# Two steps instead of three are given to TensorE one at a time at the start of the main loop

## The chip, the cores and the metric

The kernel runs on all 8 cores of one Trainium2 chip, each with its own share of the batch. The metric is the device time in microseconds of the slowest core. Cores 0 to 3 lie on one die, cores 4 to 7 on the other.

## The reference

Each of 2048 samples looks up 32 rows of 64 numbers in 32 tables. For each of the 496 pairs of rows a matrix of 64 x 64 stands between them; the 496 results and 16 further numbers go through a network of three layers.

```python
e = jnp.stack([tbl_0[ids[:, 0]], ..., tbl_31[ids[:, 31]]], axis=1)   # 2048 x 32 x 64
idx_i, idx_j = np.triu_indices(32, k=1)
left = jnp.einsum('bpd,pde->bpe', e[:, idx_i, :], W)                 # W: 496 x 64 x 64
z = jnp.sum(left * e[:, idx_j, :], axis=-1)                          # 2048 x 496
h = jnp.concatenate([z, dense_ctx], axis=1)
h = jnp.maximum(h @ W_top1 + b_top1, 0.0)                            # 512 -> 512
h = jnp.maximum(h @ W_top2 + b_top2, 0.0)                            # 512 -> 256
y = h @ W_top3                                                       # 256 -> 1
```

## The kernel before

Each core has 256 samples, in two tiles of 128 (`TB`). All is in float32.

**Gather and turn.** SyncE issues the loads of ids and weights; GpSimd issues 64 indirect DMAs, one for each table and tile (line 262). As two tables have arrived, TensorE turns their rows (line 384) into PSUM and ScalarE copies them to `x` (line 281), so that `x` has the 64 numbers of a row along the partitions. TensorE waits for the last of these 32 copies (line 385) before the main loop.

**Main loop.** `STEPS` has 62 steps, 30 "flat" and 32 "tall". They alternate nearly throughout: step 0 is flat, 1 tall, 2 flat, 3 tall, and so on.

- A flat step multiplies turned rows with weights so that the samples lie along the partitions (`left_flat`, line 409; four matmul records of 512 columns). VectorE multiplies the result by the untouched rows (`multiply_flat`, line 343) into a tile of `flat`, of which there are four. ScalarE adds up 9 of its 16 pairs (line 288); GpSimd halves the other 7 twice (lines 271, 274), and VectorE ends their sums three steps later (`end_sums`, line 358).
- A tall step has the weights as the stationary side, so that the samples lie along the columns (`left_tall`, line 422; eight matmul records of 256 columns). VectorE multiplies by `x` (`multiply_tall`, line 351) into one of six tiles of `tall`, and TensorE itself sums over the partitions, two steps together (`sum_tall`, line 435).

**Order around the change.** The engines run in the order of the program. The results of the matmuls go to `left` in PSUM, which has three slots (`NLEFT`); step k uses slot k modulo 3. After the last matmul of a step TensorE raises `left_done`; VectorE waits for it at line 361, multiplies, and raises `prod_ready`. Ahead of each step TensorE waits (lines 461 to 464):

```python
if k < CAREFUL and k:
    pe.wait_ge(prod_ready, k)
elif k >= NLEFT:
    pe.wait_ge(prod_ready, slot_free(k))
```

`slot_free(k)` is k - 2 up to the last step, so step k may overwrite its slot once the product of step k - 3 is done. For k below `CAREFUL` the wait is for the product of the step directly before. `CAREFUL` (line 109) is used nowhere else.

**After the loop.** Sums are turned and go through the three layers (lines 454, 496, 500, 502), and the result is stored.

Of the kernel before, what the change touches and what calls it, by code (L numbers as in the profile page):

```python
# [105 lines left out]

TURN = 2

CAREFUL = 3
H1_SLOT = (NSTEP - 4) % NLEFT  # L110


# [26 lines left out]
def build():  # L139
# [14 lines left out]
    with ExitStack() as ctx:  # L154
# [221 lines left out]
        def _(pe):  # L376
# [83 lines left out]
            for k in range(NSTEP):  # L460
                if k < CAREFUL and k:
                    pe.wait_ge(prod_ready, k)
# [89 lines left out]
```

## Time and profile before

| | us |
|---|---|
| median of 3 runs | 195.6 |
| the three runs | 194.69, 195.6, 196.59 |
| the profiled execution | 194.41 |
| its span, slowest core | 192.8 |
| its fastest core | 186.2 |

| engine | busy us | share of the span |
|---|---|---|
| TensorE matmuls | 108.3 | 56% |
| VectorE | 77.7 | 40% |
| ScalarE | 80.7 | 42% |
| GpSimd | 94.0 | 49% |

The span goes from the first to the last instruction of a core. The shares are averages over a stage of gathering, up to about 86 us, in which TensorE and VectorE do little, and the main loop, in which they are busy nearly throughout. Each core's first step of the main loop begins when its own last rows have been turned, at 84 to 87 us. The page of the profile is that of core 7.

### The profile page before, as it was taken

Reading aid. Unit: us, or ns where it says so; the run is one execution under the profiler, and the core shown is the slowest. Engines: PE = TensorE matmul, PEld = TensorE weight load, DVE = VectorE, ACT = ScalarE, POOL = GpSimd, SP = SyncE. Lnnn points to the kernel's source line nnn. Section 1 sums busy time; section 2 is a strip of 40 time slices with the busy share of each in tenths; the row PEclk is TensorE's granted clock in tenths of the full one; section 3 lists DMA queues with packets and bytes.
Section 4 is the critical chain, followed back from the end, with each engine's and each line's share of the span. In section 5 each row is a group of like instructions: output and inputs, shape, how many; then the busy total and the mean of one; then the engine's idle time right before and its main releaser. Section 6 shows DMA issues by size and latency. Waiting matters only on the chain.

```text
span 192.8 us, 3080 instructions; the slowest of 8 cores (186.2 to 192.8 us)
## 1 busy us (share of the span) xinstructions
PE 108.3 (56%) x856; PEld 67.0 (35%) x856; DVE 77.7 (40%) x95; ACT 80.7 (42%) x581; POOL 94.0 (49%) x133
## 2 busy tenths in 40 slices
PE   0001211221111111154059999999889999998995
PEld 0000100110000000012035554555657777786682
DVE  0000000000000000002039999999969999988011
ACT  0031111111111111104007989999996999974111
POOL 4777777777777777602004444444434444431000
PEclk9999999999999999999999999999999999999999
DMA  4999999711111111100000000000000000000000
GB/s 92 297 289 315 326 332 294 270 28 27 27 26 26 27 26 27 26 6 0 0 0 3 0 0 7 0 0 5 0 0 3 3 0 3 7 0 3 0 0 0
DMA packets 5506, 12.04 MB, mean 62 GB/s; under 512 B 2161, under 2 KB 2162, under 8 KB 5362
## 3 DMA queue, kind: packets, MB, share of 16 engines
q1 hardware_dynamic: 3442, 9.76, 15.7%
q0 software_dynamic: 2048, 2.10, 5.0%
q8 instruction: 7, 0.11, 0.2%
q14 instruction: 9, 0.07, 0.1%
HBM read 11.85 MB, written 0.00 MB: 61 GB/s over the span
## 4 chain that ended last, share of the span: by engine, by line
another core or an unknown queue 49%; PE 35%; issue 7%; DVE 7%; DVEq 0%; ACT 0%; ACTq 0%
PE left L422 11%; PE left L409 9%; PE sum_ps L435 6%; PE left L454 4%; DVE tall L351 3%; DVE flat L343 3%; PE left L402 2%; PE left L496 2%; DVE z L358 1%; PE x_ps L449 0%; PE left L500 0%; ACT h2T L311 0%; PE left L502 0%; ACT y_sb L313 0%
## 5 line engine op out<-in xcount | busy, mean ns | idle before, releaser
L288 ACT ACTIVATE flat<-flat 128x64 f32<-128x64 f32 x270 | 64.9, 242 | 23.7 <-DVE flat L343 23.7
L343 DVE TENSOR_TENSOR flat<-left,rows 128x1024 f32<-128x1024 f32 x30 | 36.4, 1214 | 90.9 <-remote 88.2
L262 POOL DMA_INDIRECT rows<-tbl,ids_sb x64 | 60.6, 946 | 18.5 <-issue 17.0
L384 PE MATMUL x_ps<-ident,rows 128*128 128x128 f32 x32 | 14.3, 446 | 69.2 <-DMA rows<-tbl,ids_sb 53.8
L288 ACT ACTIVATION_READ_ACCUMULATOR flat<-flat 128x1 f32 x270 | 50.4, 187 | 0.0
L271 POOL TENSOR_TENSOR flat<-flat 128x224 f32<-128x224 f32 x30 | 19.8, 660 | 56.3 <-DVE flat L343 56.3
L351 DVE TENSOR_TENSOR tall<-left,x 128x1024 f32<-128x1024 f32 x32 | 38.9, 1215 | 10.9 <-remote 7.6
L422 PE MATMUL left<-x,w 64*128 64x256 f32 x256 | 36.8, 408 | 4.0 <-DVE flat L343 3.4
L409 PE MATMUL left<-w,x 64*128 64x512 f32 (+2 forms) x192 | 32.3, 447 | 7.6 <-DVE tall L351 6.8
L281 ACT ACTIVATE x<-x_ps 128x128 f32<-128x128 f32 x32 | 8.9, 277 | 61.0 <-PE x_ps L384 34.9
L384 PEld LDWEIGHTS x_ps<-ident,rows 128*128 128x128 f32 x32 | 5.8, 182 | 77.4 <-issue 77.4
L422 PEld LDWEIGHTS left<-x,w 64*128 64x128 f32 x256 | 24.5, 195 | 18.1 <-issue 16.7
L409 PEld LDWEIGHTS left<-w,x 64*128 64x128 f32 x192 | 16.6, 194 | 12.9 <-issue 12.0
L435 PE MATMUL sum_ps<-tall,picks 128*32 128x256 f32 x256 | 16.9, 385 | 0.0
L274 POOL TENSOR_TENSOR flat<-flat 128x112 f32<-128x112 f32 x30 | 12.7, 423 | 4.6 <-POOL flat L271 0.5
L435 PEld LDWEIGHTS sum_ps<-tall,picks 128*32 128x32 f32 x256 | 6.8, 109 | 9.9 <-issue 6.6
L358 DVE TENSOR_REDUCE z<-flat 128x7 f32<-128x112 f32 x30 | 7.7, 257 | 0.0
L454 PE MATMUL left<-zT,w_sb 128*128 128x256 f32 x32 | 7.4, 386 | 0.0
L281 ACT ACT_TABLE_LOAD x1 | 1.3, 1283 | 12.7 <-issue 12.7
L454 PEld LDWEIGHTS left<-zT,w_sb 128*128 128x128 f32 x32 | 5.9, 190 | 1.5 <-issue 0.7
L371 DVE TENSOR_SCALAR h1T<-left,b_sb 128x256 f32<-128x256 f32 x2 | 0.9, 478 | 7.9 <-PE left L454 7.9
L402 PEld LDWEIGHTS left<-w_own_sb,x 64*128 64x128 f32 x64 | 3.9, 188 | 0.1
(26 smaller groups left out, 18.1 us busy)
## 6 DMA issues: line engine op xcount, KB each, us to landing
w<-w_cross SPq DMA_DIRECT2D x15, 512.0 KB, 6.3
rows<-tbl,ids_sb POOLq DMA_INDIRECT x64
w_sb<-w SPq DMA_DIRECT2D x1, 1024.0 KB
w_sb<-w SPq DMA_DIRECT2D x1, 512.0 KB
w_own_sb<-w_own SPq DMA_DIRECT2D x1, 256.0 KB
ids_sb<-ids SPq DMA_DIRECT2D x1, 32.0 KB, 1.7
z<-dense SPq DMA_DIRECT2D x1, 16.0 KB
w_sb<-w SPq DMA_DIRECT2D x1, 1.0 KB
```

The lines of the kernel that those rows point to most:

```text
L262: pool.indirect_dma_start(rows[:, t, f, :], None, tables[f], bass.IndirectOffsetOnAxis(ap=ids[:, t, f:f + 1], axis=0),).then_inc(rows_load ...
L271: nc.gpsimd.tensor_tensor(pairs[:, :, 0:D // 2], pairs[:, :, 0:D // 2], pairs[:, :, D // 2:D], ALU.add).then_inc(halved, 1)
L274: nc.gpsimd.tensor_tensor(pairs[:, :, 0:D // 4], pairs[:, :, 0:D // 4], pairs[:, :, D // 4:D // 2], ALU.add).then_inc(quartered, 1)
L281: nc.scalar.activation(x[:, m, t, :], x_ps[:, i % K1, :], ACT.Copy).then_inc(x_ready, 1)
L288: last = nc.scalar.activation(pair, pair, ACT.Copy, accum_out=z[:, t, c, at + r:at + r + 1])
L343: nc.vector.tensor_tensor(out, factors, right, ALU.mult).then_inc(prod_ready, 1)
L351: nc.vector.tensor_tensor(tall[:, n % NTALLS, :].rearrange("p (h c) -> p h c", h=2), left[:, slot(k), :, :], right.unsqueeze(1).broadcast_ ...
L384: nc.tensor.transpose(x_ps[:, i % K1, :], pair, ident[:, :]).then_inc(x_in_psum, 1)
L409: last = nc.tensor.matmul(at[:, h, col:col + 2 * n * D], x[halves(h), m, t, :], w[halves(h), c, col:col + 2 * n * D], start=True, stop=True)
L422: last = nc.tensor.matmul(left[:, slot(k), h, u * ROWS:(u + 1) * ROWS], w[halves(h), i, col:col + P], x[halves(h), m, :, :].rearrange("p t ...
L435: last = nc.tensor.matmul(sum_ps[32 * g:32 * (g + 1), :, :].rearrange("p t n -> p (t n)"), picks[:, 30 - 2 * s:62 - 2 * s], tall[:, i % NT ...
L454: got = nc.tensor.matmul(h1_ps[:, q, :], w1[:, c, q * P:(q + 1) * P], zT[:, c, :, :].rearrange("p t n -> p (t n)"), start=first and q % 2 ...
```

## The change

`CAREFUL` is 2 instead of 3. At k = 1 TensorE still waits for the product of step 0. At k = 2 neither branch applies any more, so no wait on `prod_ready` stands ahead of step 2. From k = 3 on nothing changes.

```diff
 TURN = 2
 
-CAREFUL = 3
+CAREFUL = 2
 H1_SLOT = (NSTEP - 4) % NLEFT
```

## Rows read from the trace of the kernel before

**Rows 1.** Spans by core: from first to last instruction, and the mean granted clock.
```profile
core 0: 188.7 us, clock 1.000
...
core 5: 192.8 us, clock 1.000
core 6: 190.7 us, clock 1.000
core 7: 192.8 us, clock 1.000
```

**Rows 2.** Timeline, core 7, TensorE: start, duration, instruction, count, idle time before and releaser.
```profile
89.64 2.08 PE L422 MATMUL left<-x,w 64*128 64x256 f32 x8 [3.36 <-DVE flat L343]
98.37 2.08 PE L409 MATMUL left<-w,x 64*128 64x512 f32 x4 [6.66 <-DVE tall L351]
100.21 1.95 PE L422 MATMUL left<-x,w 64*128 64x256 f32 x8
101.92 1.13 PE L409 MATMUL left<-w,x 64*128 64x512 f32 x4
```

**Rows 3.** Timeline, core 7, VectorE: products of steps 0 to 5.
```profile
88.16 1.23 DVE L343 TENSOR_TENSOR flat<-left,rows 128x1024 f32<-128x1024 f32 x1 [88.16 <-remote]
97.00 1.23 DVE L351 TENSOR_TENSOR tall<-left,x 128x1024 f32<-128x1024 f32 x1 [7.62 <-remote]
100.56 1.23 DVE L343 TENSOR_TENSOR flat<-left,rows 128x1024 f32<-128x1024 f32 x1 [2.33 <-PE left L409]
102.27 1.22 DVE L351 TENSOR_TENSOR tall<-left,x 128x1024 f32<-128x1024 f32 x1 [0.48 <-PE left L422]
...
103.58 1.21 DVE L343 TENSOR_TENSOR flat<-left,rows 128x1024 f32<-128x1024 f32 x1
104.72 1.21 DVE L351 TENSOR_TENSOR tall<-left,x 128x1024 f32<-128x1024 f32 x1
```

**Rows 4.** Timeline, core 0, TensorE: steps 1 to 5.
```profile
90.19 2.08 PE L422 MATMUL left<-x,w 64*128 64x256 f32 x8 [1.59 <-DVE flat L343]
93.75 2.08 PE L409 MATMUL left<-w,x 64*128 64x512 f32 x4 [1.48 <-DVE tall L351]
95.58 1.95 PE L422 MATMUL left<-x,w 64*128 64x256 f32 x8
97.29 1.81 PE L409 MATMUL left<-w,x 64*128 64x512 f32 x4
98.92 1.04 PE L422 MATMUL left<-x,w 64*128 64x256 f32 x8
```

**Rows 5.** Timeline, core 0, VectorE: products of steps 1 to 4.
```profile
92.37 1.23 DVE L351 TENSOR_TENSOR tall<-left,x 128x1024 f32<-128x1024 f32 x1 [2.44 <-PE left L422]
95.93 1.23 DVE L343 TENSOR_TENSOR flat<-left,rows 128x1024 f32<-128x1024 f32 x1 [2.33 <-PE left L409]
97.64 1.22 DVE L351 TENSOR_TENSOR tall<-left,x 128x1024 f32<-128x1024 f32 x1 [0.48 <-PE left L422]
...
99.21 1.23 DVE L343 TENSOR_TENSOR flat<-left,rows 128x1024 f32<-128x1024 f32 x1 [0.18 <-PE left L409]
```

**Rows 6.** Timelines of VectorE, cores 4, 5 and 6: the product of step 1.
```profile
93.66 1.23 DVE L351 TENSOR_TENSOR tall<-left,x 128x1024 f32<-128x1024 f32 x1 [3.83 <-PE left L422]
...
96.95 1.23 DVE L351 TENSOR_TENSOR tall<-left,x 128x1024 f32<-128x1024 f32 x1 [6.89 <-remote]
...
93.88 1.23 DVE L351 TENSOR_TENSOR tall<-left,x 128x1024 f32<-128x1024 f32 x1 [3.92 <-PE left L422]
```

**Rows 7.** Busy time by stretch, core 7: length, then each engine with instructions.
```profile
core 7: us, PE busy (x) PEld busy (x) DVE busy (x) ACT busy (x) POOL busy (x), PEclk, DMA share, GB/s
...
106.00:126.00 20.00, 19.82 (x164) 10.52 (x163) 19.80 (x26) 18.18 (x147) 8.85 (x17) 1.00 0.01 2
```

**Rows 8.** Timeline of VectorE, core 6: the product of step 4.
```profile
100.85 1.23 DVE L343 TENSOR_TENSOR flat<-left,rows 128x1024 f32<-128x1024 f32 x1 [0.31 <-PE left L409]
```

**Rows 9.** The page, core 7: granted clock in 40 slices, tenths of full speed.
```profile
PEclk9999999999999999999999999999999999999999
```

## The prediction

> **What bounds the kernel now.** I began with spans by core [rows 1]. The slowest core is core 7 with 192.8 us, core 5 equals it, core 6 needs 190.7 and core 0 only 188.7. All run the same program, so the question is where core 7 loses 4.1 us.
>
> The reader then follows the first steps of the main loop on core 7, TensorE beside VectorE [rows 2, 3]. Line 409 is a flat step's multiplication by weights, line 422 a tall one's, and lines 343 and 351 are VectorE's products of them. Step 1's matmuls begin at 89.64, and its product at 97.00. Step 2's matmuls wait for that product (6.66 us of idle time, released by line 351) and begin at 98.37. Steps 3 and 4 follow at 100.21 and 101.92 without a wait for a product. This wait of step 2 is the one that the change takes away.
>
> Core 0 shows the same steps undisturbed [rows 4, 5]. Its step 1 goes from matmul start 90.19 to product start 92.37, so 2.18 us pass; core 7 needs 97.00 - 89.64 = 7.36 us for the same. Product 1 on core 7 is thus 5.18 us late. The releaser is given as "remote", with no cause that the profile shows. On cores 4, 5 and 6 the same product starts at 93.66, 96.95 and 93.88 after 3.83, 6.89 and 3.92 us of idle time, against 2.44 on core 0 [rows 5, 6]. Cores 5 and 7 set the end of the kernel through this late product.
>
> Behind the first steps VectorE is the bound. Between 106 and 126 us it is busy for 19.80 of 20.00 us, TensorE for 19.82 and ScalarE for 18.18 [rows 7]; two steps cost it 1.14 + 1.31 = 2.45 us (103.58 to 104.72, and 102.27 to 103.58, the latter with a short reduction in it) [rows 3]. From the product of step 4 to the end is a fixed tail: 192.8 - 103.58 = 89.22 us on core 7, 188.7 - 99.21 = 89.49 on core 0, 190.7 - 100.85 = 89.85 on core 6 [rows 1, 3, 5, 8]. So a gain at step 4's product is a gain at the end, give or take half a microsecond.
>
> **The change, part by part.** It removes one wait of TensorE, at k = 2, and moves no instruction and no DMA. Step 2's matmuls no longer wait for product 1, but only for step 1's matmuls to pass. At k = 1 the wait for product 0 stays. At k = 3 the wait for product 0 is met already; at k = 4 TensorE needs product 1, whose slot it overwrites. What was queued behind the removed wait is steps 2 and 3; both come forward together.
>
> *Undisturbed core* (core 0). A flat step follows a tall one after 97.29 - 95.58 = 1.71 us, and a tall one a flat one after 95.58 - 93.75 = 1.83 [rows 4]. New step 2: 90.19 + 1.71 = 91.90 in place of 93.75, 1.85 earlier; step 3 at 93.73, step 4 at 95.44, each 1.85 earlier. Product 1 is done by 92.37 + 1.23, ahead of step 4. Products follow their matmuls by 2.18 (93.75 to 95.93) and 2.06 us (95.58 to 97.64) [rows 4, 5], so product 3 starts at 95.79. If step 4's matmuls are fast by then, product 4 starts 1.31 behind product 3, at 97.10 in place of 99.21: 2.11 earlier. The gain is 1.85 to 2.1 us here.
>
> *Core 7.* Step 1 is not moved, so its product stays at 97.00, if what is late arrives at the same moment. TensorE now uses the wait: step 2 at 89.64 + 1.71 = 91.35, step 3 at 93.18, done by 95.2. Products 2 and 3 find their matmuls done and follow back to back, at 97.00 + 1.14 = 98.14 and 99.28, in place of 100.56 and 102.27. Step 4's matmuls can begin 1.37 us after product 1 starts (97.00 to 98.37, as step 2's do now), so at 98.37. What follows depends on TensorE's clock.
>
> The durations show two levels: four flat matmuls take 2.08 us early and 1.13 at 101.92 [rows 2], eight tall ones 1.95 and then 1.04 [rows 4]; those are the levels 1.2 and 2.4 GHz, even though the page's row of the granted clock reads 9 throughout [rows 9]. On core 7 the clock rose about 3.6 us after TensorE began to work without pause at 98.37. In the new order it works without pause from 89.64 to 95.2 and then pauses until 98.37.
>
> - If it is at the upper level at 98.37, step 4 takes 1.1 us, and product 4 is bound by VectorE: 99.28 + 1.31 = 100.59 in place of 103.58, 2.99 earlier.
> - If it is at the lower level, it repeats today's pattern from 98.37: steps at 98.37, 100.21 and 101.92, products at 100.55, 102.27 and 103.58. These are then products 4, 5 and 6 in place of 2, 3 and 4. Product 5 was at 104.72, so the gain is 2.45.
>
> The Trainium skill (TensorE: Matmul & The Clock Gate, "Why this matters for your kernels") advises against idle gaps between bursts of matmuls, as the clock can return to its lower level. By that rule the sum would be 2.45; without it 2.99. No row of this trace shows a pause of that kind behind a fast stretch.
>
> I take 2.8 us, nearer the upper bound, as TensorE has worked through 5.6 us without pause by then, more than the 3.6 behind which the clock rose today. The removed wait instruction itself costs nothing: its engine stands idle there. The cover for TensorE's early work is VectorE's idle time; where that is absent the gain falls to the 1.85 of core 0. Core 6 gains about 2.4 us (product 2 at 93.88 + 1.14 = 95.02 for 97.44, a product start 3.56 behind product 1 as on core 0) and ends near 188.3; core 7 remains the slowest, at 190.0.
>
> The profiled execution took 194.41 us, with a span of 192.8, so 1.6 lie around the span; it would be 191.6. The median of the runs is 195.6, 1.2 above the profiled one; 195.6 - 2.8 = 192.8. All three timed runs are at 194.69 or more. A run without late products would be near 188.7 + 1.6 = 190.3, so something of this size recurs in each run.
>
> **Rivals.**
> - *Each early product is late by its own amount.* If signals from TensorE are slow in this stretch, rather than held to one moment, those of steps 2 and 3 can be 5.18 us late also. Step 3's matmuls would normally let product 3 start at 93.18 + 2.06 = 95.24, so it would start at 100.42, and product 4 at 101.73, 1.85 earlier than today: 193.7. For it: products 0 and 1 of core 7 are both late (0 less so). Against: products 2 and 3 follow today with 2.33 and 0.48 us of idle time as on core 0.
> - *The lateness goes away.* Cores 5 and 7 show it where all engines stand idle. If TensorE's work keeps it from happening, core 0 type cores set the end: 188.7 - 1.85 + 1.6, and 1.2 for the median, 189.7; a part of it gives 191. For it: it occurs only in the pauses that the one-at-a-time order makes. Against: it hits step 1, and the pause behind step 1's matmuls begins before steps 2 and 3 could have changed VectorE's state.
> - *The lateness comes once more (the other side).* Denser work at the start of the loop brings a further late product, behind product 1. With 5.18 us more on product 2, it starts at 98.14 + 5.18 = 103.3 in place of 100.56: 2.8 us later, 198.4. The case decides once the new lateness exceeds the 2.8 us won, and shows as slower by 1% from 4.8 us. For it: nothing shows what causes the lateness, and it follows the first heavy work. Against: today steps 2 to 4 are as dense as the new ones, and nothing is late there.
> - *No effect at the end.* If a later wait swallowed the gain the time stays 195.6. The equal tails on cores whose step 4 lies 4.4 us apart speak against it; it gets 3 in 100.
>
> **How the numbers follow.** Chances: forecast 0.50, own lateness 0.18, goes away 0.13, once more 0.16, no effect 0.03. About 1% (2.0 us) is what a measurement of this kernel can tell from no change; the three runs span 1.9. Faster by over 1% means below 193.6. The forecast lies 0.8 below that, so 0.37 of its 0.50 count as faster; 0.05 of the own lateness and 0.12 of the lateness gone do too, 0.54 in all. Slower by over 1% is above 197.6: 0.13 of the once-more case. The rest, 0.33, is within 1%. The range goes from 190.6, with most of the going-away case, to 196.2, with half of the once-more case outside. The forecast's own range is 192.0 to 194.0.
>
> **What would show it.** Right: on every core step 2's matmuls start 1.7 us behind step 1's, with no idle time released by line 351; on core 7 products 2 and 3 stand 1.14 us apart behind product 1, and product 4 about 3.6 behind it, not 6.6; the tail stays near 89.3. Wrong: idle time with a "remote" releaser ahead of products 2 to 4; product 1 itself at another moment; step 4 to 6 at 2 us each after a pause; or a tail over 90 us.

## The result and the profile after

The changed kernel takes 193.31 us at the median of 4 runs (193.1 to 193.94). Its ratio to the kernel before is 0.9897, with a 95% interval of 0.9861 to 0.9933: some 2.0 us or 1.0% faster. The whole interval lies below 1, so the gain is clear of the noise, though small. The forecast was 192.8 us. (One of the four executions of the kernel before, at 207.39 us, was disturbed and is left out of the ratio.)

Spans by core of the changed kernel, which answer to [rows 1]:

```profile
core 0: 186.3 us, clock 1.000
core 1: 191.7 us, clock 0.982
...
core 3: 190.3 us, clock 1.000
...
core 5: 183.1 us, clock 1.000
```

"Late" is said below of the two cores of a chip on which product 1 starts at about 97 us. They are now 1 and 3, on the other die. That is no effect of the change: in each of the four series of experiments the late cores are two of one die, and the same two for the kernel before and for its variants. So the rows of a late core are to be compared with a late core, core 1 or 3 of after with core 7 of before.

Timeline of VectorE, core 1 of the changed kernel, which answers to [rows 3]:

```profile
88.67 1.23 DVE L343 TENSOR_TENSOR flat<-left,rows 128x1024 f32<-128x1024 f32 x1 [88.67 <-remote]
96.74 1.23 DVE L351 TENSOR_TENSOR tall<-left,x 128x1024 f32<-128x1024 f32 x1 [6.85 <-remote]
97.88 1.22 DVE L343 TENSOR_TENSOR flat<-left,rows 128x1024 f32<-128x1024 f32 x1
99.01 1.22 DVE L351 TENSOR_TENSOR tall<-left,x 128x1024 f32<-128x1024 f32 x1
...
100.32 1.22 DVE L343 TENSOR_TENSOR flat<-left,rows 128x1024 f32<-128x1024 f32 x1
102.00 1.22 DVE L351 TENSOR_TENSOR tall<-left,x 128x1024 f32<-128x1024 f32 x1 [0.47 <-PE left L422]
...
103.71 1.23 DVE L343 TENSOR_TENSOR flat<-left,rows 128x1024 f32<-128x1024 f32 x1 [0.31 <-PE left L409]
105.97 1.23 DVE L351 TENSOR_TENSOR tall<-left,x 128x1024 f32<-128x1024 f32 x1 [1.03 <-PE left L422]
```

Product 1 is as late as before. Products 2, 3 and 4 follow it without idle time, product 4 at 3.58 us behind it (100.32 - 96.74) where it was 6.58 [rows 3]. But then products 5, 6 and 7 wait for TensorE.

Timeline of TensorE on the same core, which answers to [rows 2], and the busy time by stretch behind it (the third number from the right end is the granted clock; columns as in [rows 7]):

```profile
90.14 2.08 PE L422 MATMUL left<-x,w 64*128 64x256 f32 x8 [4.01 <-DVE flat L343]
91.98 1.91 PE L409 MATMUL left<-w,x 64*128 64x512 f32 x4
93.69 1.06 PE L422 MATMUL left<-x,w 64*128 64x256 f32 x8
98.11 2.08 PE L409 MATMUL left<-w,x 64*128 64x512 f32 x4 [3.36 <-DVE tall L351]
99.95 1.95 PE L422 MATMUL left<-x,w 64*128 64x256 f32 x8
101.65 1.95 PE L409 MATMUL left<-w,x 64*128 64x512 f32 x4
103.53 1.25 PE L435 MATMUL sum_ps<-tall,picks 128*32 128x256 f32 x16
```

```profile
92.00:98.00 6.00, 2.75 (x14) 1.37 (x10) 1.26 (x2) 0.24 (x3) 0.00 (x0) 0.93 0.00 0
98.00:102.00 4.00, 3.89 (x14) 2.69 (x16) 3.53 (x4) 2.63 (x21) 1.40 (x3) 0.50 0.01 4
```

Step 2 stands 1.84 us behind step 1, with no wait for product 1. TensorE came to its upper clock in step 3 (eight matmuls in 1.06 us) and paused for 3.36 us. Behind the pause the granted clock is 0.50, which is the level of 1.2 GHz, and steps 4, 5 and 6 take 2.08, 1.95 and 1.95 us.

Core 3 of the same execution is the other case. Step 3 still took 1.95 us there, so the clock had not yet risen; the pause was shorter, 1.82 us, and behind it the clock was at its upper level (TensorE, then VectorE):

```profile
95.04 1.95 PE L422 MATMUL left<-x,w 64*128 64x256 f32 x8
98.81 1.13 PE L409 MATMUL left<-w,x 64*128 64x512 f32 x4 [1.82 <-DVE tall L351]
99.94 1.13 PE L422 MATMUL left<-x,w 64*128 64x256 f32 x8
```

```profile
97.43 1.23 DVE L351 TENSOR_TENSOR tall<-left,x 128x1024 f32<-128x1024 f32 x1 [6.19 <-PE left L422]
...
101.01 1.22 DVE L343 TENSOR_TENSOR flat<-left,rows 128x1024 f32<-128x1024 f32 x1
102.14 1.21 DVE L351 TENSOR_TENSOR tall<-left,x 128x1024 f32<-128x1024 f32 x1
```

What matters can be put into one number for a late core: from the start of product 1 to the end of the span.

| kernel, late core | product 1 at | end minus product 1 | against before |
|---|---|---|---|
| before, core 7 | 97.00 | 192.8 - 97.00 = 95.80 | |
| changed, core 3 (upper clock behind the pause) | 97.43 | 190.3 - 97.43 = 92.87 | -2.93 |
| changed, core 1 (clock falls in the pause) | 96.74 | 191.7 - 96.74 = 94.96 | -0.84 |

The other profiled executions in which step 1 alone is held back and product 1 is late fall into the same groups. On late cores whose mean granted clock was 1.0, from product 1 to the end are 92.82 to 92.88 us (five cores of the versions with spare matmuls below). At 0.991 they are 93.79 and 93.97. At 0.982 they are 94.73 to 95.00 (three more cores with the changed order of steps).

The last column is not the gain of the median. The profiled execution before, at 194.41 us, was 1.2 below the median of 195.6; the profiled one of the changed kernel, at 193.25, is at its median. 0.84 us on core 1 and that 1.2 together are the 2.0 of the ratio. The kernel before varies here too: on its eight cores from product 1 to the end are 95.80 to 96.82 us, and core 7 has the least.

### The profile page after: what moved, and what is told of

It is laid out like the page before. It is cut to its first block, busy times and chain, and to the rows that moved or that the text cites. A ratio compares the mean times of both kernels' runs of the same rounds, so it can differ in the third digit from the quotient of the medians.

```text
span 191.7 us, 3079 instructions; the slowest of 8 cores (183.1 to 191.7 us)
## 1 busy us (share of the span) xinstructions
PE 109.9 (57%) x856; PEld 67.7 (35%) x856; DVE 77.8 (41%) x95; ACT 80.7 (42%) x581; POOL 94.0 (49%) x133
## 4 chain that ended last, share of the span: by engine, by line
another core or an unknown queue 49%; PE 34%; issue 7%; DVE 7%; DVEq 0%; ACT 0%; ACTq 0%
PE left L422 11%; PE left L409 9%; PE sum_ps L435 6%; PE left L454 4%; DVE tall L351 3%; DVE flat L343 3%; PE left L402 2%; PE left L496 2%; DVE z L358 1%; PE x_ps L449 0%; PE left L500 0%; ACT h2T L311 0%; PE left L502 0%; ACT y_sb L313 0%
## 5 line engine op out<-in xcount | busy, mean ns | idle before, releaser
L409 PE MATMUL left<-w,x 64*128 64x512 f32 (+2 forms) x192 | 34.0, 464 | 4.3 <-DVE tall L351 3.5
L409 PEld LDWEIGHTS left<-w,x 64*128 64x128 f32 x192 | 17.1, 198 | 9.2 <-issue 8.1
```

The costliest lines, as they stand in the source:

```text
L409: last = nc.tensor.matmul(at[:, h, col:col + 2 * n * D], x[halves(h), m, t, :], w[halves(h), c, col:col + 2 * n * D], start=True, stop=True)
```

## The experiments

### More and fewer steps one at a time

**No step one at a time.**

```diff
-CAREFUL = 2
+CAREFUL = 1
```

> No step is given one at a time: the wait of step 1 for the product of step 0 goes too. Theory A (the late products of the first steps arrive at a fixed moment of the span, about 97 us on the late cores): product 1 stays near 96.5 to 97.5 us on the two late cores, the time stays within 0.5% of the changed kernel (193.3 us). Theory B (each product that VectorE waits for with nothing else going on is late by an amount of its own): with signals 0 and 1 given together one wait is saved, product 1 stands 1.1 to 1.7 us behind product 0 on all cores, product 0 as late as before (88.7 to 90), so the slowest core gains some 7 us and the time is near 187.

Measured: 193.54 us at the median of 6 runs (193.37 to 193.64), beside 195.18 for the kernel before in the same series. VectorE, then TensorE, core 1:

```profile
88.94 1.23 DVE L343 TENSOR_TENSOR flat<-left,rows 128x1024 f32<-128x1024 f32 x1 [88.94 <-PE left L422]
97.06 1.23 DVE L351 TENSOR_TENSOR tall<-left,x 128x1024 f32<-128x1024 f32 x1 [6.89 <-remote]
```

```profile
85.91 1.95 PE L422 MATMUL left<-x,w 64*128 64x256 f32 x8
87.62 1.95 PE L409 MATMUL left<-w,x 64*128 64x512 f32 x4
...
98.43 2.08 PE L409 MATMUL left<-w,x 64*128 64x512 f32 x4 [6.99 <-DVE tall L351]
```

Step 1's matmuls start 4.2 us earlier than in the changed kernel, and product 1 still comes at 97.06. On core 3 product 1 stands at 97.50. Both, and the time, are as theory A expected, and B falls: the signal of step 1 arrives near 97, however early the work is done. On core 5, where nothing is late, product 1 moves from 90.04 to 87.92, and the core's span from 183.1 to 180.8. On the late cores the clock falls here too (0.973 to 0.982 in every run). No interval of the ratio was worked out, so the two medians are only set side by side.

**One more step one at a time.**

```diff
-CAREFUL = 2
+CAREFUL = 4
```

> The other way: steps 1, 2 and 3 are each given only after the product before (the changed kernel does it for step 1, the kernel before for steps 1 and 2). On the late core product 1 stays near 97, product 2 3.56 and product 3 7.1 us behind it, against 5.27 in the kernel before: the time is 1.8 to 2.5 us above the kernel before, ratio 1.009 to 1.013. If the first steps did not carry through to the end, it would be 1.00.

Measured: 197.76 us, ratio to the kernel before 1.0119 (1.0096 to 1.0142), inside what was expected. VectorE, core 7:

```profile
97.41 1.22 DVE L351 TENSOR_TENSOR tall<-left,x 128x1024 f32<-128x1024 f32 x1 [6.91 <-remote]
100.96 1.23 DVE L343 TENSOR_TENSOR flat<-left,rows 128x1024 f32<-128x1024 f32 x1 [2.33 <-PE left L409]
104.52 1.23 DVE L351 TENSOR_TENSOR tall<-left,x 128x1024 f32<-128x1024 f32 x1 [2.33 <-PE left L422]
...
106.22 1.23 DVE L343 TENSOR_TENSOR flat<-left,rows 128x1024 f32<-128x1024 f32 x1 [0.31 <-PE left L409]
```

Products 1, 2 and 3 are 3.56 us apart. Product 4 starts 106.22 - 97.41 = 8.81 us behind product 1, 2.2 later than the 6.58 of the kernel before [rows 3]. From product 1 to the end are 196.8 - 97.41 = 99.39 us, 3.6 more than on core 7 of the kernel before; the rest arises behind product 4, where steps 4 and 5 still take 1.94 us each. This profiled execution was the slowest of the four (198.34 us); at the medians the difference is 2.5 us. What happens to the first steps is carried to the end.

**The changed kernel once more**, in another series.

> The changed kernel itself, timed in the company of the others of this series. Theory C (TensorE's signals are held until near 97 on two cores of one die): 193.3 us again, ratio to the kernel before 0.988 to 0.992; product 1 near 97 on the two late cores, product 4 3.6 us behind it. If the gain hung on the chip of the first comparison, the ratio would be 0.995 or more.

Measured: 193.64 us, ratio 0.9905 (0.988 to 0.993). Product 1 stands at 97.17 and 97.00 on the late cores, and product 4 3.58 us behind it on both. The granted clock of both late cores was 0.982 or 0.991 in all six executions, and in the first comparison at least one late core had 0.982 in each of four. So the clock falls in every one of these ten executions of the changed kernel, on at least one late core; in the profiled execution of the kernel before all cores stand at 1.0.

### Whose signal is late

**Witnesses.** GpSimd and ScalarE wait for step 1's matmuls as well.

```diff
...
                                             ALU.add).then_inc(quartered, 1)
+                    if k == 0:
+                        for b in range(10):
+                            nc.gpsimd.memset(beat[:, 64 * b:64 * (b + 1)], 0.0)
+                        pool.wait_ge(left_done, 2)
+                        nc.gpsimd.memset(seen_by_pool[:, :], 0.0)
...
                     add_up(k)
+                if k == 0:
+                    act.wait_ge(left_done, 2)
+                    nc.scalar.activation(seen_by_act[:, :], ident[:, 0:64], ACT.Copy)
```

> Added to the changed kernel: after the halvings of step 0 GpSimd writes ten small tiles, then waits for the signal of step 1's matmuls and writes one more; ScalarE waits for the same signal behind its sums of step 0 and copies a small tile. If TensorE's signal itself is late (theory C), all three engines see it at one late moment, near 97 us on two cores of a die and near 93.5 on its other two. If VectorE alone is held up, GpSimd and ScalarE see it at about 92 us, 2.2 us behind the first matmul of step 1, and VectorE at 97. If the whole core stands still, the ten small writes show a gap. Time 193 to 195.

Timeline of core 7, a late one, all engines:

```profile
89.60 2.08 PE L433 MATMUL left<-x,w 64*128 64x256 f32 x8 [3.23 <-DVE flat L354]
...
90.65 0.92 POOL L281 MEMSET beat<- 128x64 f32 x10
...
97.00 0.26 ACT L304 ACTIVATE seen_by_act<-ident 128x64 f32<-128x64 f32 x1 [5.30 <-remote]
97.01 1.23 DVE L362 TENSOR_TENSOR tall<-left,x 128x1024 f32<-128x1024 f32 x1 [7.66 <-remote]
97.02 0.15 POOL L283 MEMSET seen_by_pool<- 128x64 f32 x1 [5.46 <-remote]
```

Three engines see the signal within 0.02 us of each other, at 97.0, 7.4 us behind the first matmul; on core 0 they see it at 92.71 to 92.73, 2.2 behind it. On the two other cores of the late die, 4 and 6, product 1 stands at 93.94 and 93.87, as expected. So TensorE's signal is late, and no receiver is. The ten small writes ran without a gap, and TensorE itself went on with steps 2 and 3 at 91.44 and 93.14; the core does not stand still.

**Spare matmuls in the gather.**

```diff
+WARM = 6
...
+                if i >= len(ARRIVALS) - WARM:
+                    for _ in range(3 if i < len(ARRIVALS) - 1 else 1):
+                        nc.tensor.matmul(left[:, 2, 1, 0:P], ident[:, :], ident[:, :], start=True, stop=True)
```

> Added to the changed kernel: 16 spare matmuls of 128 columns on the identity behind the last six turned pairs, into a slot of PSUM that is overwritten later. They keep TensorE at work in the pauses of the gather. If the clock can be brought up ahead of the loop, step 0 and 1 take 1.0 us instead of 2.1 and the slowest core gains 1 to 3 us. Theory A on the late products: product 1 stays near 97 on the late cores, and the time is within 1 us of the changed kernel. If the late products come from TensorE or the power of the first heavy work, they go away with the work spread out, and the time falls to 187 to 189.

Measured: 200.06 us, ratio 1.0252 (1.023 to 1.0274), a miss for each account. ScalarE on core 1, which waits here for a turned pair:

```profile
83.10 0.28 ACT L282 ACTIVATE x<-x_ps 128x128 f32<-128x128 f32 x1 [11.32 <-remote]
...
96.20 0.28 ACT L282 ACTIVATE x<-x_ps 128x128 f32<-128x128 f32 x1 [12.83 <-remote]
```

With more TensorE work in the gather it is the signals of the turned pairs that are late, by 11 and 13 us. The moment at which the last of them is let go, 96.2, is nearly that of product 1 in the other kernels; here the last pairs had not been turned by then, so the loop began later. Behind it nothing was late (product 1 stood 2.7 us behind product 0). On the other die, core 5 ended at 183.3, as in the changed kernel, and step 0 was still at the lower clock. Both edits together:

```diff
-CAREFUL = 2
+CAREFUL = 1
```

> Both edits: no step one at a time and the spare matmuls in the gather. Theory A (a fixed moment): 191 to 193 us, product 1 still near 97 on the late cores. Theory B (a lateness for each wait): 185 to 187 us, with the first four steps without a pause.

198.27 us, ratio 1.0154 (1.0132 to 1.0176), a miss in the same way; no theory had the late signals move to the turned pairs.

### When it is late

**A late start.**

```diff
...
+            pool.wait_ge(picks_ready, 1)
+            for b in range(18):
+                if b:
+                    pool.wait_ge(idled, b)
+                nc.gpsimd.memset(idle[:, 1024 * (b % 8):1024 * (b % 8 + 1)], 0.0).then_inc(idled, 1)
...
             pe.wait_ge(picks_ready, 1)
+            pe.wait_ge(idled, 18)
```

> GpSimd writes 18 tiles of 1024 columns one after the other behind the gather, and TensorE waits for the last ahead of step 0, so the main loop starts some 17 us later, at 100 to 105 us. Theory A (signals are held until a moment of the span, 93.5 to 97.5): nothing is late any more; on all eight cores product 1 stands 2.2 us behind the first matmul of step 1, and the cores of the two dies end within 3 us of each other. Theory D (the lateness belongs to the first dense work, whenever it comes): product 1 is late again by some 5 us on two cores and 1.3 on two more.

Measured: 204.11 us, one run. The spans of the eight cores are 200.3 to 202.5. On core 0:

```profile
108.84 1.23 DVE L358 TENSOR_TENSOR tall<-left,x 128x1024 f32<-128x1024 f32 x1 [2.44 <-PE left L430]
...
113.00 1.21 DVE L350 TENSOR_TENSOR flat<-left,rows 128x1024 f32<-128x1024 f32 x1
```

Product 1 has 2.44 us of idle time ahead of it on all eight cores. Nothing is late once the loop begins some 17 us behind the gather (the last pair was turned at 85.26, step 0 began at 102.99): theory D, that it belongs to the first dense work, falls.

**The same with the kernel before's order.**

```diff
-CAREFUL = 2
+CAREFUL = 3
```

> The late start (18 tiles written by GpSimd ahead of step 0) with the kernel before's order, so that step 2 waits for product 1 again, and no product is late. The prediction's account of an undisturbed core is tested alone: from the first matmul of step 1 to product 4 it should be 9.0 us (core 0 of the kernel before: 99.21 - 90.19) against 6.9 to 7.2 in the late start with the changed order, so 1.85 to 2.1 us more, and the spans of all eight cores 1.6 to 2.3 us longer: 202 to 205 us. If the gain existed only where a product is late, the spans would be equal to those of the late start.

Measured: 207.29 us, one run. Core 0:

```profile
109.11 1.22 DVE L358 TENSOR_TENSOR tall<-left,x 128x1024 f32<-128x1024 f32 x1 [2.44 <-PE left L430]
...
115.69 1.21 DVE L350 TENSOR_TENSOR flat<-left,rows 128x1024 f32<-128x1024 f32 x1
```

From product 1 to product 4 it takes 6.58 us on core 0 and 6.58 to 6.97 on all eight, 6.73 at the mean; with the changed order it took 4.16 on core 0 and 3.81 to 4.74, 4.23 at the mean. The removed wait is worth 2.5 us on an undisturbed core, more than the 1.85 to 2.1 expected. The spans are longer by 2.0 to 3.7 us, where 1.6 to 2.3 were expected. So the gain does not hang on a late product.

**Half the gather.**

```diff
-                for f in (2 * m, 2 * m + 1):
+                for f in (2 * m, 2 * m + 1) if t == 0 else ():
...
-                fields = rows[:, t, :, :]
+                fields = rows[:, 0, :, :]
...
-                pe.wait_ge(rows_loaded[i], 32)
+                if t == 0:
+                    pe.wait_ge(rows_loaded[i], 32)
...
-                pair = rows[:, t, 2 * m:2 * m + 2, :].rearrange("p f d -> p (f d)")
+                pair = rows[:, 0, 2 * m:2 * m + 2, :].rearrange("p f d -> p (f d)")
```

> Only the first tile's 32 of the 64 indirect DMAs are issued; the second tile uses the first one's rows, so this kernel leaves out half of the gather. The loop starts some 38 us earlier, near 47 us. Theory C (TensorE's signals are held while something that the gather has piled up drains): the drain ends earlier too, product 1 is late by less than 5 us or not at all, and the loop's lateness ends before 60. Theory A in its literal form (a moment of the span near 97): product 1 would only come near 97. Theory D (first dense work): product 1 is late by some 5 us again, near 60.

The loop began at 61 to 63 us, as the turning itself takes 0.97 us a pair, and not near 47. On core 5:

```profile
67.54 1.22 DVE L351 TENSOR_TENSOR tall<-left,x 128x1024 f32<-128x1024 f32 x1 [2.44 <-PE left L423]
```

Nothing is late on any core; all spans lie between 160.1 and 162.1. That refutes theory A in its literal form, by which product 1 would only come near 97. It does not show that the lateness goes with the gather, as theory C has it. Here the loop starts at 61 us and in the late start beyond 100, so neither has a first step between 84 and 97 us, and a hold that belongs to this stretch of the span would look the same. And since the loop here starts some 17 us behind the last gathered rows, the run can't tell either whether half a gather leaves less behind or whether there was time enough.

### What the pause costs

**Spare matmuls in the pause.**

```diff
+FILL = 3
...
+                if k == 3:
+                    for _ in range(FILL):
+                        nc.tensor.matmul(x_ps[:, :, :].rearrange("p k n -> p (k n)"), ident[:, :], w[:, 0, :], start=True, stop=True)
                 if k in Z_FLAT_AT:
```

> Added to the changed kernel: three spare matmuls of 512 columns behind step 3, on the identity, into a bank of PSUM that nothing else uses then. They fill some 2.6 us of the pause in which TensorE waits for product 1. Theory: on the late cores TensorE's clock no longer falls in the pause, steps 4 to 6 take about 1.1 us each instead of 2, and the slowest core gains about 2 us: 191.3, ratio to the kernel before 0.978 to 0.982. The cores without a late product are held up by up to 2.6 us, and end some 2 us later, at 185 to 189, still ahead of the slowest. Rival: the clock does not matter, as VectorE is the bound from product 4 on: 193.3, or slower by the spare work.

Measured: 192.15 us, ratio 0.9863 (0.9827 to 0.9898). That is less than the 191.3 us and 0.978 to 0.982 expected, and the interval reaches that of the changed kernel (0.9861 to 0.9933). A second series:

> The kernel with three spare matmuls behind step 3 once more, to settle whether it beats the changed kernel (ratios 0.9897 and 0.9905 in two series). If the clock's fall in the pause is the difference, 191.7 to 192.3 us and a ratio of 0.980 to 0.987. If the first series was luck, 0.990.

Measured: 191.89 us (191.41 to 192.03), ratio 0.9831 (0.9796 to 0.9865). All eight cores show a granted clock of 1.0 in all six executions. TensorE, then VectorE, on late core 7:

```profile
94.85 2.84 PE L472 MATMUL x_ps<-w,ident 128*128 128x512 f32 x6
98.44 1.13 PE L410 MATMUL left<-w,x 64*128 64x512 f32 x4 [0.74 <-DVE tall L352]
99.57 1.13 PE L423 MATMUL left<-x,w 64*128 64x256 f32 x8
```

```profile
97.07 1.23 DVE L352 TENSOR_TENSOR tall<-left,x 128x1024 f32<-128x1024 f32 x1 [6.89 <-remote]
...
100.65 1.21 DVE L344 TENSOR_TENSOR flat<-left,rows 128x1024 f32<-128x1024 f32 x1
101.78 1.21 DVE L352 TENSOR_TENSOR tall<-left,x 128x1024 f32<-128x1024 f32 x1
```

Steps 4 and 5 take 1.13 us instead of 2.08 and 1.95, product 5 no longer waits, and from product 1 to the end are 189.9 - 97.07 = 92.83 us. That is core 3's case of the changed kernel (92.87), now on both late cores, with product 1 where it was. So the fall of the clock is the cause of the difference. The other six cores pay for it (186.5 to 189.4 us, instead of 183.5 to 186.6 in the second series of the changed kernel), where there was room. This version beats the kernel before. It was not timed beside the changed kernel; by the ratios it beats it too, as the interval here lies below that of the changed kernel's second series and overlaps that of its first by 0.0004.

**Two spare matmuls instead of three.**

```diff
-FILL = 3
+FILL = 2
```

> Two spare matmuls instead of three, so some 1.9 us of the pause are filled instead of 2.8. The pause left on the late cores is then about 1.4 to 1.6 us. If a short rest of the pause is harmless, the clock stays up and the time equals that with three within 0.3 us, and the cores without a late product end 0.9 us earlier. If the clock falls on a late core in some executions, the time lies between, 192 to 193.5.

Measured: 191.94 us (191.58 to 192.75), ratio 0.9836 (0.98 to 0.9872): at the median no difference. But in two of six executions the clock fell on one or both late cores, and those took 192.75 and 192.55. In the profiled one, core 7 had a pause of 2.59 us left, and the clock was down in step 5:

```profile
94.03 1.98 PE L472 MATMUL x_ps<-w,ident 128*128 128x512 f32 x4
98.60 1.21 PE L410 MATMUL left<-w,x 64*128 64x512 f32 x4 [2.59 <-DVE tall L352]
99.73 2.08 PE L423 MATMUL left<-x,w 64*128 64x256 f32 x8
```

## Why the prediction came out as it did

**The direction and the place were right.** The gain is made between product 1 and product 4 and reaches the end: 2.93 us on core 3 against 2.99 forecast for the case of the upper clock, and 2.5 us the other way, at the medians, with one more step held back.

**The pattern on the late core was right.** Products 2, 3 and 4 were forecast at 1.14, 2.28 and 3.59 us behind product 1; on core 1 they are at 1.14, 2.27 and 3.58. Product 1 stayed where it was, as "what is late arrives at the same moment" wanted. The run without any step one at a time shows this best, with product 1 at 97.06.

**The step that was mis-sized is the clock behind the pause.** The prediction took 2.8 us, near its upper bound of 2.99, on the ground that TensorE had worked for longer than the rise had taken, and put the lower bound at 2.45. Both parts were off. The clock does fall: it did on core 1, and on at least one late core of each of ten executions. And when it falls it costs 2.1 us (94.96 - 92.87), not 0.5; on the cores at 0.991 it costs 0.9 to 1.1. The prediction had named the signs of this itself, as ones of being wrong: "step 4 to 6 at 2 us each after a pause; or a tail over 90 us". Both came on core 1. The lower bound assumed that the clock would rise again 3.6 us behind the pause, as in [rows 2]. Up to product 5 that fits: it began 5.26 us behind product 1, against 102.27 - 97.00 = 5.27 in the forecast. But on core 1 step 6 was slow too, and product 7 began 105.97 - 96.74 = 9.23 us behind product 1. Product 7 of the kernel before, core 7, stands at

```profile
107.16 1.21 DVE L351 TENSOR_TENSOR tall<-left,x 128x1024 f32<-128x1024 f32 x1
```

which is 107.16 - 97.00 = 10.16 us behind. So 0.93 us of the gain were left there, not 2.45. With spare matmuls in the pause the clock stays, and the gain is 0.0169 of 195.51, or 3.3 us. So of the some 3 us that the removed wait is worth, the changed kernel gives about one back in the pause that it makes.

The warning of the Trainium skill (TensorE: Matmul & The Clock Gate, "Why this matters for your kernels") against idle gaps between bursts agrees with core 1, whose clock fell after a pause of 3.36 us. The prediction named it and took the other side, though no row of its trace showed a pause behind a fast stretch, as it says itself.

**That the time came out near was in part luck.** The forecast added 1.2 us to its profiled execution, 191.6, as the kernel before had its median that far above its own. The profiled execution took 193.25, 1.65 more than forecast, and the median, 193.31, lies beside it. The clock's cost, put too low, and the 1.2 us, which did not recur, partly cancel; 0.5 us remain.

**The undisturbed core** was put at 1.85 to 2.1 us and measures 2.5, at the mean of eight cores with nothing late. The prediction counted step 3 at the lower clock; with work without pause from step 1, TensorE often reached the upper clock in step 3 already (1.10 us for it on core 4 of the changed kernel).

**"Core 7 remains the slowest, at 190.0"** missed: the late cores were 1 and 3, at 191.7 and 190.3.

**The rivals.** "Each early product is late by its own amount" is refuted: products 2 and 3 have no idle time ahead of them. "The lateness goes away" and "once more" did not happen either. "The tail stays near 89.3" held for core 3 (190.3 - 101.01 = 89.29), not for core 1 (191.7 - 100.32 = 91.38), which is the clock again. The sum of "once more" was off: it took the delay at product 2, against 100.56, while the prediction reckons every other case at product 4. There, 103.30 + 1.14 + 1.31 = 105.75 against 103.58 is 2.2 us later, so 197.8 and not 198.4.

**What stays open** is what holds TensorE's signals. Shown is that they are TensorE's, that they are let go near 93.5 to 94 on two cores and near 97 on two others of one die, that nothing is late where the loop starts some 17 us behind the gather, and that more TensorE work in the gather brings it forward to the turned pairs. That the gather causes it is argued, not shown. Only argued is also a link with the recording itself: on the late die the records of signals are incomplete, which would explain the releaser "remote". They are as incomplete in the late start, where nothing is late (804 to 866 records of signals on the cores of one die, 2068 to 2070 on the other), so this alone does not make a signal late. The view of waits names the DMA for 23 of TensorE's waits ahead of a turned pair on late core 1, and for 30 on core 5:

```profile
PE x_ps L384 <- DMA rows<-tbl,ids_sb: 54.1, 23, 12.4
...
PE x_ps L384 <- DMA rows<-tbl,ids_sb: 68.1, 30, 12.8
```

The Trainium skill (NOTIFIC — the notification-queue block, "7.1 Overflow: three behaviours, one of which stalls the engine") describes a mode in which a full record queue stalls its producer. No run here shows that this happened; a kernel without recording was not run.

## What to carry to other kernels

Taking a wait away makes work earlier and can leave a pause behind it; ask what TensorE's clock does in that pause, and price the fall over all steps up to the next rise, since it cost up to 2.1 us here where the wait was worth 3. Where the slowest core is set by something late, compare late cores with late cores and count from the late event to the end. Spare matmuls can hold the clock through a pause whose length is known; they pay only where the other cores have room.

## What the runs showed of the hardware

- TensorE's signals can reach all other engines late together (97.00, 97.01 and 97.02 us on three engines, with the matmuls modelled to end at 91.7), while TensorE goes on with its next matmuls. In these runs this came only up to some 14 us behind the last turned pair (82.89 to 96.74 on core 1 of the changed kernel), or ahead of it when TensorE did more work, and on one die of each chip.
- The clock fell in or just behind pauses of 3.36 us and 2.59 us, and stayed up through one of 0.74; behind one of 1.82 us it was up, though step 3 ahead of that pause had still run at the lower level. The profile's row of the granted clock read 1.0 for the slow first steps of the loop, too; the level has to be taken from the durations of equal matmuls (2.08 against 1.13 us).
